# Attention outputs on 64x64 tiles over two banks, and another order of work at the turns between stages

**Profiler page.** The page is one execution under the profiler, slowest core; times in us unless marked ns, Lnnn a source line. Parts: engine busy times, 40 slices in busy tenths (PEclk is TensorE's granted clock), DMA queues, the critical chain, the costliest instruction groups (busy, mean ns, idle before and its releaser), DMA issues.

```text
span 356.6 us, 10956 instructions
## 1 busy us (share of the span) xinstructions
PE 335.3 (94%) x4771; PEld 212.5 (60%) x4771; DVE 185.6 (52%) x302; ACT 164.1 (46%) x293; POOL 57.1 (16%) x129
## 2 busy tenths in 40 slices
PE   7999999668999999999999799998999999999993
PEld 4478997657777777777777476765443333333331
DVE  0322337333535555565445644545594666668663
ACT  1222464124444455544454544453665575556621
POOL 0000020400422222233232012200031001110100
PEclk9699999899999999999999899999999999999997
DMA  7999781001000000000000040000000220000001
GB/s 224 413 380 357 328 332 27 1 2 32 2 4 2 3 2 4 3 2 4 3 2 4 2 119 5 2 2 2 0 2 3 81 70 30 31 29 2 31 29 59
DMA packets 10626, 23.41 MB, mean 66 GB/s; under 512 B 4892, under 2 KB 7236, under 8 KB 9556
## 3 DMA queue, kind: packets, MB, share of 16 engines
q1 hardware_dynamic: 8098, 21.56, 16.8%
q10 hardware_dynamic: 2482, 1.16, 1.3%
HBM read 20.58 MB, written 2.13 MB: 64 GB/s over the span
## 4 chain that ended last, share of the span: by engine, by line
PE 88%; DVE 5%; issue 3%; DMA 1%; ACT 1%; SPq 0%; ACTq 0%
PE bank L756 86%; PE bank L1114 2%; DMA wg<-in_L_tok_W 1%; DVE s_t L515 1%; DVE h2w L697 1%; DVE rstd L551 1%; DVE o_sb L543 1%; PE bank L949 0%; ACT h L456 0%; ACT std L400 0%; DVE x_t L554 0%; DVE y_sb L705 0%; DVE var L711 0%; DVE o_ln L720 0%; ACT w_t L387 0%
## 5 line engine op out<-in xcount | busy, mean ns | idle before, releaser
L387 ACT ACTIVATE w_t<-bank 128x512 f32<-128x512 f32 x63 | 34.2, 595 | 59.5 <-PE bank L756 59.4
L756 PE MATMUL bank<-x_sb,a_w 64*64 64x256 f32 (+1 forms) x1024 | 58.5, 378 | 3.1 <-issue 3.1
L756 PEld LDWEIGHTS bank<-x_sb,a_w 64*64 64x64 f32 x1024 | 48.2, 136 | 12.0 <-issue 4.4
L697 DVE SCALAR_TENSOR_TENSOR h2w<-bank,nb,w_bc 128x512 f32<-128x512 f32 x64 | 44.8, 746 | 17.8 <-PE bank L756 17.4
L543 DVE TENSOR_TENSOR o_sb<-bank,dup 128x512 f32<-128x512 f32 x64 | 41.1, 684 | 24.4 <-PE bank L756 24.3
L515 DVE COPY s_t<-bank 64x256 f32<-64x256 f32 x32 | 19.4, 608 | 48.2 <-PE bank L756 47.9
L362 ACT ACTIVATE s_t<-bank 64x256 f32<-64x256 f32 x32 | 19.8, 618 | 51.4 <-PE bank L756 51.1
L456 ACT ACTIVATE h<-bank,scb 128x512 f32<-128x512 f32 x32 | 24.9, 777 | 31.5 <-PE bank L756 31.5
L756 PE MATMUL bank<-s_t,q_w 64*64 64x256 f32 x512 | 37.4, 391 | 0.0
L756 PE MATMUL bank<-h,w_s 64*64 64x512 f32 x256 | 36.7, 595 | 0.7 <-ACT std L400 0.4
L374 ACT ACTIVATE q_sb<-bank 128x512 f32<-128x512 f32 x64 | 34.9, 607 | 5.0 <-PE bank L756 4.9
(11 more groups left out here) (105 smaller groups left out, 347.4 us busy)
## 6 DMA issues: line engine op xcount, KB each, us to landing
x_sb<-in_x SPq DMA_DIRECT2D x8, 1152.0 KB, 8.2
x_sb<-in_x SPq DMA_DIRECT2D x8, 896.0 KB, 11.2
w_bc<-w_dram SPq DMA_DIRECT2D x4, 512.0 KB, 6.7
result<-o_ln SPq DMA_DIRECT2D x8, 256.0 KB, 2.1
g_bc<-in_L_ffn_g ACTq DMA_DIRECT2D x1, 256.0 KB, 14.5
s_bc<-in_L_ffn_v ACTq DMA_DIRECT2D x1, 256.0 KB, 14.7
wg<-in_L_tok_W ACTq DMA_DIRECT2D x2, 72.0 KB
wg<-in_L_tok_W SPq DMA_DIRECT2D x2, 72.0 KB
```

The costliest lines, as they stand in the source:

```text
L387: nc.scalar.activation(dst, bank[w_bank[j]][:, :].rearrange("p (k h t) -> p k h t", k=2, h=HP), ACT.Copy).then_inc(w_done, 1)
L697: nc.vector.scalar_tensor_tensor(h2w[:, n % 2, j, ep, :], bank[z2_bank(s, j)][:, :], nb2[:, ep:ep + 1], w_bc[:, ep, cols], ALU.max, ALU.mu ...
L756: return nc.tensor.matmul(o, lhs_t, rhs, start=start, stop=stop, skip_group_check=True)
```

**Old kernel.**

| what | before |
|---|---|
| median of 3 runs | 358.07 us |
| profiled execution, its time / its span | 358.37 us / 356.6 us |
| TensorE busy | 335.3 us, 94% of the span |
| VectorE / ScalarE / GpSimd busy | 185.6 / 164.1 / 57.1 us |
| chain of waits: TensorE's share | 88% (L756: 86%) |
| granted clock 9.0 to 15.6 us / 15.6 to 61.6 us | 0.55 / 1.00 |
| granted clock 66.0 to 75.2 us / 78.3 to 196.0 us | 0.81 / 1.00 |
| one copy of 128x256 from a bank (L533) | 424 ns |
| load of `e_nat`, two of 64 KB, issue to landing | 17.8 us |

**Reference program.**

```python
def tokenizer(x, W):                       # x (8, 64 channels, 128 steps, 64 variates)
    patches = overlapping patches of 16, stride 8      # 16 patches, edge padding
    xf = rfft(patches, norm='ortho')
    h = concat([xf.real, xf.imag]) @ W.T    # (8, 1024 tokens, 64)

def attention(s, Q, E):                    # 8 heads, Q and E (8, 64, 64)
    qs = einsum('bti,hij->bhtj', s, Q)
    Omega = einsum('bhtj,buj->bhtu', qs, s) * tril
    es = einsum('hij,buj->bhui', E, s)
    return einsum('bhtu,bhui->bti', Omega, es)

h = layernorm(h + attention(h))

def ffn(x, ...):                           # 8 experts, 64 hidden
    w = softmax(mean(x, 0) @ Wr + br)
    h = relu(bn(einsum('bfd,edh->bfeh', x, W1) + b1))
    h = relu(bn(einsum('bfeh,ehk->bfek', h, W2) + b2))
    y = einsum('bfeh,ehd->bfed', h, Wo) + bo
    return einsum('bfed,fe->bfd', y, w)

h = layernorm(h + ffn(h))
```

**Patch.** The attention outputs contract over the 128 partitions of `e_c` and `w_t`. They were matmuls of 128x64 tiles into bank 6; they become twice as many of 64x64 tiles, with the lower row half summed into bank 6 and the upper into bank 7, and VectorE adds the two into `sums`. Token rows and states move to the upper columns of the same two banks, so their copies come in two halves, as does the root. At the start, E is loaded and centred ahead of the first tokenizer unit. Token rows 2 move into the first round, the last tokenizer unit waits for less, and the first mask goes ahead of that unit's copies. The small matmuls for output biases, logits, gate rows and bias rows are placed in rounds 9, 10, 12 and 13, each followed by a wait ahead of the outputs. In the last round, layer 1 of the feed-forward network takes the place of the queries.

```diff
-        q_bank, p_bank, w_bank, r_bank, f_bank = (0, 1), (2, 3), (4, 5), 6, 7
+        q_bank, p_bank, w_bank = (0, 1), (2, 3), (4, 5)
+
+        r_bank, f_bank, par_bank = (6, 7), 7, 0
...
+            for h2 in range(2):
+                act.dma_start(e_nat[:, :, h2, :],
+                              att_e[HP * h2:HP * h2 + HP].rearrange("hp i j -> i hp j")).then_inc(e_loaded, 16)
...
-                act.dma_start(e_nat[:, :, h2, :],
-                              att_e[HP * h2:HP * h2 + HP].rearrange("hp i j -> i hp j")).then_inc(e_loaded, 16)
...
-                act.wait_ge(r_mm, m + 1)
+                act.wait_ge(sums_done, m + 1)
                 if m >= 1:
                     act.wait_ge(var_mm, m)
-                nc.scalar.activation(sq[:, :], bank[out_bank(m)][:, 0:GT], ACT.Square).then_inc(sq_done, 1)
+                nc.scalar.activation(sq[:, :], sums[:, :], ACT.Square).then_inc(sq_done, 1)
 
             def root(m):
                 act.wait_ge(var_mm, m + 1)
                 if m >= 1:
                     act.wait_ge(rstd_done, m)
-                nc.scalar.activation(std[:, :], bank[r_bank][:, GT:2 * GT], ACT.Sqrt,
-                                     bias=eps_ln[:, :]).then_inc(std_done, 1)
+                for j in range(2):
+                    last = nc.scalar.activation(std[ROWS[j], :], bank[r_bank[j]][ROWS[j], 0:GT], ACT.Sqrt,
+                                                bias=eps_ln[ROWS[j], :])
+                last.then_inc(std_done, 1)
+
...
-                if m == HOOK + 2:
+                if m == HOOK + 3:
                     bias_rows(0, f_bank)
                 if m == 0:
                     act.wait_ge(wr_loaded, 32)
                     nc.scalar.activation(wr_s[:, :], wr_nat[:, :], ACT.Copy, scale=1.0 / B).then_inc(wr_done, 1)
+                if m == NG - 1:
+                    act.wait_ge(bn_step, 7)
+                    hidden1(0)
                 if m >= 1:
                     square(m - 1)
...
-            act.wait_ge(bn_step, 7)
-            hidden1(0)
+            hidden1(1)
             square(NG - 1)
             for s in range(NS):
                 n, ep = s // EP, s % EP
-                if s + 1 < NS:
-                    hidden1(s + 1)
                 if s == 0:
                     root(NG - 1)
+                elif s + 1 < NS:
+                    hidden1(s + 1)
...
+            dve.wait_ge(e_mm, 1)
+            nc.vector.tensor_copy(e_c[:, :, :, :].rearrange("p a h d -> p (a h d)"), bank[f_bank][:, :]).then_inc(e_done, 1)
...
-                nc.vector.tensor_copy(s_tok[:, m % 4, :, :],
-                                      bank[f_bank][:, GT:2 * GT].rearrange("p (k d) -> p k d", k=KC)).then_inc(st_done, 1)
+                for j in range(2):
+                    last = nc.vector.tensor_copy(s_tok[ROWS[j], m % 4, :, :],
+                                                 bank[r_bank[1 - j]][ROWS[j], GT:2 * GT].rearrange("p (k d) -> p k d", k=KC))
+                last.then_inc(st_done, 1)
 
             def states(m):
                 dve.wait_ge(state_mm, m + 1)
                 if m:
 
                     dve.wait_ge(g_own, adds_through(m - 1))
-                nc.vector.tensor_copy(st_sb[:, :, :],
-                                      bank[f_bank][:, 0:GT].rearrange("p (k d) -> p k d", k=KC)).then_inc(state_done, 1)
+                for j in range(2):
+                    last = nc.vector.tensor_copy(st_sb[ROWS[j], :, :],
+                                                 bank[r_bank[j]][ROWS[j], GT:2 * GT].rearrange("p (k d) -> p k d", k=KC))
+                last.then_inc(state_done, 1)
...
+            def sum_rows(m):
+
+                dve.wait_ge(r_mm, m + 1)
+                if m + 2 < NG:
+
+                    dve.wait_ge(state_mm, m + 4 if m + 3 < NG else NG)
+                if m:
+                    dve.wait_ge(x1_done, m)
+                    dve.wait_ge(sq_done, m)
+                nc.vector.tensor_copy(sums[:, :], bank[r_bank[0]][:, 0:GT]).then_inc(half_done, 1)
+                dve.wait_ge(half_done, m + 1)
+                nc.vector.tensor_tensor(sums[:, :], sums[:, :], bank[r_bank[1]][:, 0:GT], ALU.add).then_inc(sums_done, 1)
...
                 dve.wait_ge(rstd_done, m + 1)
-                src = bank[r_bank][:, 0:GT] if m < NG - 1 else x1_t[:, p, tok(c)]
-                nc.vector.tensor_tensor(x1_t[:, p, tok(c)], src, rstd[:, :], ALU.mult).then_inc(x1_done, 1)
+                nc.vector.tensor_tensor(x1_t[:, p, tok(c)], sums[:, :], rstd[:, :], ALU.mult).then_inc(x1_done, 1)
...
             nc.vector.tensor_scalar(nb2[:, :], scb[:, 1, 1, :], -1.0, None, ALU.mult).then_inc(bn_step, 1)
             states(1)
             tokens(6)
-            token_rows(2)
+            mask_scores(0, 0)
             tokens(7)
-            mask_scores(0, 0)
...
             for m in range(NG):
                 mask_scores(m, 1)
                 if m == 0:
-                    output_weights()
+                    token_rows(2)
+                if m == HOOK - 1:
+                    output_biases()
                 if m == HOOK:
                     logits(0, f_bank)
-                if m == HOOK + 1:
+                if m == HOOK + 2:
                     gate_rows(0, f_bank)
-                if m + 2 < NG:
+                if m >= 1:
+                    sum_rows(m - 1)
+                if 1 <= m < NG - 2:
                     states(m + 2)
                 if m + 1 < NG:
                     mask_scores(m + 1, 0)
+                if m == 0:
+                    states(2)
                 if m + 3 < NG:
                     token_rows(m + 3)
                 if m == 0:
-                    output_biases()
+                    output_weights()
                 if m == NG - 1:
                     last_values()
                 if m >= 1:
...
+                    sum_rows(NG - 1)
...
             keep_clock(3)
+            keep_clock(1, 256)
...
@@ -777,8 +796,6 @@
                 pe.wait_ge(x_loaded[p % 2][half], 32 * (p // 2 + 1))
                 if u == NU - 1:
 
-                    pe.wait_ge(st_done, 3)
-                    pe.wait_ge(par_done, 1)
                     pe.wait_ge(state_done, 2)
...
+                if a == 2:
+
+                    pe.wait_ge(par_done, 1)
...
             def outputs(m):
                 c, p = m // PAIRS, m % PAIRS
                 pe.wait_ge(w_done, 4 * m + 4)
-                if m == NG - 1:
-
-                    pe.wait_ge(state_done, NG)
-                    pe.wait_ge(st_done, NG)
-                elif m:
-                    pe.wait_ge(x1_done, m)
-                else:
-                    pe.wait_ge(bo_done, 1)
+                if m:
+                    pe.wait_ge(std_done, m)
+                pe.wait_ge(st_done, min(m + 4, NG))
                 for hp in range(HP):
                     for j in range(2):
-                        mm(bank[out_bank(m)][ROWS[j], 0:GT], e_c[:, j, hp, :], w_t[:, m % 2, j, hp, :], start=(hp == 0),
-                           stop=False)
+                        for r in range(2):
+                            mm(bank[r_bank[r]][ROWS[j], 0:GT], e_c[ROWS[r], j, hp, :], w_t[ROWS[r], m % 2, j, hp, :],
+                               start=(hp == 0), stop=False)
 
             def residual(m):
 
                 c, p = m // PAIRS, m % PAIRS
                 for j in range(2):
-                    last = mm(bank[out_bank(m)][ROWS[j], 0:GT], c_mat[ROWS[1 - j], :], s_t[ROWS[1 - j], 2 * p + j, tok(c)],
-                              start=False)
+                    last = mm(bank[r_bank[1 - j]][ROWS[j], 0:GT], c_mat[ROWS[1 - j], :],
+                              s_t[ROWS[1 - j], 2 * p + j, tok(c)], start=False)
                 last.then_inc(r_mm, 1)
 
             def variance(m):
 
                 pe.wait_ge(sq_done, m + 1)
-                if m == NG - 1:
-
-                    pe.wait_ge(x1_done, m)
+
+                pe.wait_ge(state_done, min(m + 4, NG))
                 for j in range(2):
-                    last = mm(bank[r_bank][ROWS[j], GT:2 * GT], ones[ROWS[j], :], sq[ROWS[j], :])
+                    last = mm(bank[r_bank[j]][ROWS[j], 0:GT], ones[ROWS[j], :], sq[ROWS[j], :])
                 last.then_inc(var_mm, 1)
...
@@ -912,25 +927,25 @@
                 if m:
 
                     pe.wait_ge(state_done, m)
+                if m == 2:
+
+                    pe.wait_ge(t_dve, NU)
+                    pe.wait_ge(t_act, NU)
...
-                        last = mm(bank[f_bank][ROWS[j], GT + D * k:GT + D * k + D], s_t[ROWS[1 - j], 2 * p + j, at],
+                        last = mm(bank[r_bank[1 - j]][ROWS[j], GT + D * k:GT + D * k + D], s_t[ROWS[1 - j], 2 * p + j, at],
                                   id64[ROWS[1 - j], :])
...
             def state(m):
                 pe.wait_ge(st_done, m + 1)
-                if m == 2:
-
-                    pe.wait_ge(t_act, NU)
-                    pe.wait_ge(t_dve, NU)
                 for k in range(KC):
```

(141 more changed lines are left out.)

**Predicted.** TensorE was taken as the bound, 335.3 us busy in a span of 356.6. The terms summed as 358.1 - 9.9 - 4.8 + 0.3 + 0.6 - 1 = 343.3 us; 343.5 us was predicted, range 338.5 to 350.

**Effect.** Change in run time: -0.68%.

The changed kernel takes 356.51 us, the median of 15 runs (354.08 to 357.19), against 358.12 us of the kernel before (15 runs too): a ratio of 0.9932 (0.991 to 0.9955). It is faster by 0.7%, where 343.5 us was predicted. Seven of the 15 times lie between 354.1 and 354.8 us and eight between 356.5 and 357.2. The profiled run took 354.47 us and is of the lower seven, so its span of 352.7 us is 3.9 us shorter than the span before, where the medians differ by 1.6 us.

What follows compares the result with a forecast made beforehand.

Steps and rivals of the forecast that it cites:

- the start: Kernel start: E must land before the first tokens, taking 14 us; tokens 1.5 us later, 0.9 us regained, net loss 0.6.
- a late E with the clock low behind it: Start: E lands 8 us late at low clock; with VectorE and hook delays about 361 us; chance of slower 0.02.
- Turn from the tokenizer: Tokenizer to attention: TensorE's idle times and low-clock stretch, 10.7 us, go; 0.8 kept for a wait; gain 9.9 us.
- Outputs on 64x64 tiles: Attention rounds: queries and outputs fall from 2.90 to 2.60 us; gain 0.3 in each of 16 rounds, 4.8 us.
- VectorE stays off the path: Attention rounds: VectorE pays 1.7 us more on some 5.8 in a round of 10.0, yet TensorE stays the bound.
- Gate work: Gate rows: 2.21 us idle and about 1.5 at lower clock go; four bank 7 hooks lose 4; net 0.3 lost.
- Turn to the feed-forward: Attention to feed-forward network: an earlier layer 1 fills gaps; gain 1 us.

**Why the prediction was wrong.**

The changed kernel took 356.51 us where 343.5 was predicted. The main cause of the small gain is the start. The change makes TensorE wait for the loads of E and of the identity before the first tokenizer unit, and puts E's matmuls and fillers behind that wait. TensorE stood idle for 11.47 us, until 21.75, and the tokenizer began at 27.31 us instead of 15.57. With E's matmuls alone put back into the tokenizer, ahead of unit 5, and the loads left in the new order, the kernel took 342.03 us, a ratio of 0.960 to the kernel before against 0.9932 for the change. The same early E put alone into the kernel before raised its span from 356.6 to 368.3 us.

- **The step that failed: the start, "tokens start 1.5 us later", net 0.6 us lost with E's 0.9 us taken off.** The tokenizer began 11.74 us later, 10.8 net. The prediction let E's load take 14 us from its issue at about 3 us, so until 17, and let the tokenizer begin as soon as it lands. The duration itself was near: E's two loads took 11.7 and 15.8 us, the second issued at 2.9, so E was there at 18.7. That is 1.7 us more.

  Two terms were put at nothing, without a reason given. The wait takes in the identity too, behind E on the same queue, which landed at 21.7: 3.1 us more. With the identity's part of the wait left out and nothing else changed, the tokenizer began at 24.24 us, 3.07 earlier, behind 8.61 us of idle time.

  And E's 32 matmuls and four fillers stand between the wait and the tokenizer, at a granted clock of 0.51: 5.56 us more. At the full clock the same instructions take about 2.8 us (0.9 for E's at 45.7 us in the trace before, 1.9 for half of eight fillers in the run of 342.03 us), so half of the term is the clock. With the 1.4 us from 15.57 to 17, which had been forecast, it comes to 1.4 + 1.7 + 3.1 + 5.6 = 11.8 us, the measured 11.74 but for rounding. The prediction named a late E with the clock low behind it only as what would spoil its forecast.

  Before, the identity issued at 2.1 us took 8.4 us; put behind E it took 18.2. The load in the kernel before, then those in the changed kernel, as issues, KB each and median us to landing:

```profile
ident<-in_ident ACTq DMA_DIRECT2D x1, 64.0 KB, 8.4
```

```profile
e_nat<-in_L_attn_E ACTq DMA_DIRECT2D x2, 64.0 KB, 13.8
ident<-in_ident ACTq DMA_DIRECT2D x1, 64.0 KB, 18.2
```

  Meanwhile x was loading; all loads together moved 371 to 389 GB/s. The Trainium skill ("DMA: Bandwidth & Descriptors", section "Queues, rings and completion order") says that each DMA engine takes the descriptors of a ring in order, round-robins between rings, and lets a load's semaphore signal land only after every earlier write of that engine. By that rule the identity's signal cannot come ahead of E's, and both share the engines with x; the trace agrees, with E at 18.7 us and the identity at 21.7.
- **Turn from the tokenizer, 9.9 us gained: right.** The idle times of 4.12, 3.07 and 1.78 us and the stretch at the lower clock are gone. From the first tokenizer matmul to the second scores the time fell by 12.25 us; 0.9 of that is E's block moved away, and 0.5 came back within the first two rounds, among it 0.83 us of waiting for the copied state where 0.8 was put. That leaves 10.8, of which some 0.6 are matmuls for the output biases that moved to a later round and 0.4 a first round with shorter outputs, so the turn itself gave about 9.9.
- **Outputs on 64x64 tiles, 4.8 us gained: right.** It was put at 0.3 us a round. A round went from 10.02 to 9.63 us, 0.39 less or 6.2 us over 16 rounds; with 128x64 tiles put back alone the round was 10.02 us again and the time rose by 1.5 points, 5.4 us. Most of it is not the outputs themselves (by the distance from one instruction to the next, 16 x 0.107 or 32 x 0.054 us, both 1.7) but the changes of tile form around them: from the queries' first matmul to the outputs' it takes 1.03 us before and 0.86 after. The Trainium skill ("TensorEngine Tiling (Array Packing)", section "Key Properties") says that changing the tiling mode drains TensorE; the traces agree, with 0.17 us less ahead of the outputs and 0.14 less behind their start (1.87 to 1.73).
- **VectorE stays off the path: right.** It works 26 us more, 7.2 us a round instead of 5.5, and with that work and 128x64 tiles the round was 10.02 us, as before.
- **Gate work, 0.3 us lost: about right in sum, not in its parts.** The kernel before lost 3.7 us at the gate rows (2.21 idle, the rest at a lower clock); four small groups of matmuls that borrow bank 7 ahead of the outputs were put at 1 us each. Over the eight rounds that hold them, what exceeds eight plain rounds was 6.8 us before (86.93 - 8 x 10.02) and 7.8 us after (84.80 - 8 x 9.63), 1.0 lost. Some 0.6 of that are the bias matmuls that moved here from the first round, which leaves 0.4. The waits ahead of the outputs were 0.59 us for the gate rows, 1.65 for the bias rows and 0.18 or less for the other two.
- **Turn to the feed-forward, 1 us gained: wrong.** The stretch took 20.35 us before and 20.31 after. The earlier layer 1 filled no gap in sum: TensorE's idle times there come to 1.2 us before and 1.4 after, the longest of them now 0.57 us ahead of the variance, on the squares. Three of the shorter outputs lie in the stretch, by the gain of a round some 1.2 us less (3 x 0.39), so the new order by itself gave nothing or lost about 1 us; where was not taken apart.

The other terms come to 10.8 + 3.9 = 14.7 us gained in the spans, close to the 15.4 us of the prediction. With E's matmuls put back behind the start, the ratio of 0.960 makes 343.8 us of the 358.12 before, inside the predicted range; 2.5 us of that are an earlier start that the prediction did not have, so the nearness to its 343.5 is in part luck.

**What to carry to other kernels.**

Before work that waits for a load is moved ahead of the stream, look up when each load that it waits for will land: the issue, the loads ahead of it on its queue, and the traffic beside it, not the one load alone. Count also what stands behind the wait, and at which clock it will run after the idle time. A wait ahead of everything is paid in full if TensorE bounds all that follows: put into the kernel before, it cost 11.4 us at the start and 11.7 at the end; taken out of the changed kernel, it gave 14.2 us at the start and 13.3 at the end, with E's matmuls of 0.9 us moved in between. Where a stream of 64x64 matmuls has a single group of another tile form, cutting that group to the form of its neighbours gains its two transitions (0.39 us a round here), if VectorE has room for the addition.

**What had not been expected of the hardware.**

- The fillers ahead of the tokenizer took 6.63 us in the kernel before, with TensorE idle 0.81 us ahead of the small matmuls at 6.7 us and the clock granted at 0.55 from 9.0 to 15.6. In the changed kernel with E's matmuls put back, which has one filler of half width more and no idle there, the same eight instructions took 3.70 us at 1.00, and the tokenizer began at 13.10 instead of 15.57 us. The filler is a part of the change, so the wait for E may have hidden a gain of some 2.5 us. That the filler is the cause is not shown: it was not tried alone, the early E in the kernel before had no idle time there either without it, and with it one run had 0.60 us.
- Behind the wait of 1.65 us for the bias rows the next outputs took 1.96 us in the changed kernel and 3.30 us in the kernel that does not wait for the identity, 1.34 us more at a lower clock (0.97 from 200 to 250 us against 1.00). The 15 times of the changed kernel lie at 354.1 to 354.8 us with a mean clock of 0.970 to 0.979, or at 356.5 to 357.2 with 0.964 to 0.969. Such a place may be what parts them; that is not shown, as the one trace is of the first kind.
